# A vision tower on 8 cores: a shorter softplus in the scan, the skip as a matmul, the gate from PSUM, and work moved between four engines

## The chip, the cores and the metric

The program runs on 8 cores of one Trainium2 chip. Every core does the same work on its own 8 images; no core waits for another. The time is the device time of the slowest core in microseconds (us). Of one core, the text names these engines: TensorE (PE in the profile; its weight loads PEld), VectorE (DVE), ScalarE (ACT), GpSimd (POOL) and SyncE (SP), which issues the transfers.

## The reference

The tower makes tokens from patches, runs a bidirectional Mamba layer, a weighted mixture of experts, a mixing of Fourier modes and a last layer. The change touches the Mamba block alone (`x` is 197 tokens by 128; 256 inner channels, 16 states):

```python
dbc = xc @ xproj_w.T
dt = jax.nn.softplus(dbc[..., :r] @ dt_w.T + dt_b)
Bm = dbc[..., r:r + n]
Cm = dbc[..., r + n:]
A = -jnp.exp(A_log)
def step(h, inp):
    dt_t, B_t, C_t, x_t = inp
    dA = jnp.exp(dt_t[..., None] * A)
    h = dA * h + (dt_t * x_t)[..., None] * B_t[:, None, :]
    y = jnp.einsum('bdn,bn->bd', h, C_t)
    return (h, y)
...
y = jnp.moveaxis(ys, 0, 1) + xc * Dp
y = y * silu(z)
return y @ out_w.T
```

`softplus(x)` is computed as relu(x) + log(1 + e), with e = exp(-|x|). The logarithm is split at an edge: a polynomial in v = min(e, EDGE), plus the part of the logarithm past the edge, which is a relu of Ln.

## The kernel before

Channels lie on the 128 partitions, tokens along the free axis: a tile of two images is 394 columns, both halves of the 256 channels are 788. The Mamba layer is a row of 8 **units** (n, d): n = 0 to 3 is the pair of images, d the direction. A unit has 16 **steps** k, one for each state. In step k:

- ScalarE makes the decays, two exponentials of 394 columns for each state (`decay_early`, `decay_late`). Three banks of PSUM hold them in such a way that the late half of a state can be written only when the scan of the state before it has ended, and the early half when the one before that has. States 8 and 9, and in some units 1 and 2, are held in SBUF instead and are made earlier (`decay_sbuf`).
- GpSimd makes the drive of state k + 1 (`drive`, L1578), into a ring of four.
- VectorE scans state k (`scan`, L1671), then multiplies the scan of state k - 1 by C (`read_out`, L1682). C comes from a one-buffer bank that TensorE fills (`spread_c`, L1258) once the read-out before has ended.
- TensorE adds the product to y in PSUM with the identity (`add`, L1267).

Between these, each engine carries a fixed list of side work, at fixed steps: for the **following** unit the convolution (TensorE, steps 2 and 4, copied to SBUF by ScalarE at steps 3 and 5), the silus (ScalarE, step 6), the projections (step 7, 8) and the softplus (`project_act`, `project_dve`, `project_pool`, steps 8 to 14). For the unit **before** it the skip (VectorE, step 2), the gate (GpSimd, step 5), the output projection (TensorE, step 10), and the layer norms: squares and an inverse root on ScalarE (steps 11 and 12), the product on GpSimd (`norm`, L1593, step 13), and beside it in units (n, 0) a sum (L1605), in units (n, 1) a shift (L1598). The last product of the softplus is `dtx = dt * xc` on GpSimd (L417, step 14), from which drive 0 of the following unit is made; a reset of the first token (L419) frees its decays. After step 15 of units (n, 0) with n > 0, ScalarE switches its table and makes four gelus between TensorE's `up` matmuls.

Every engine takes its own list strictly in order. What stands in it was written out by hand; semaphores alone order the engines among each other. The first unit's projections lie in the token stage before the scans, and after unit (3, 1) the mixture of experts follows.

In the names of the rows, `scan` is the tile with dt, dtx, mag and v; `mb_rings` holds drives, scans and products; `mb_ps` is PSUM with the decays, C and y; `mb_conv_ps` holds the projections.

## Time and profile before

| | us |
|---|---|
| median of 3 runs | 714.28 (713.84 to 715.53) |
| the profiled execution | 714.1 |
| its span on the slowest core (2) | 712.3 |
| spans of the 8 cores | 706.5 to 712.3 |
| VectorE busy | 608.9 (85%) |
| TensorE busy | 539.9 (76%) |
| ScalarE busy | 407.2 (57%) |
| GpSimd busy | 377.6 (53%) |

The token stage lasts until about 101 us, the eight units from there to about 551 us, the mixture to about 650 us, the rest to the end. A line of a timeline gives the start, the duration and, in brackets, the time that the engine sat idle before it and what ended that. An instruction of VectorE or ScalarE starts some 0.08 us before the one ahead of it ends, so that a row of them takes a little less than its durations added.

### The profile page before, as it was taken

What the parts mean: (1) busy time and instruction counts of PE and PEld (TensorE: products, weight loads), DVE (VectorE), ACT (ScalarE), POOL (GpSimd) and SP (SyncE); (2) the same over time, 40 slices, a digit from 0 to 9 for tenths busy, and PEclk for the clock granted to TensorE, in tenths of its full rate; (3) what the DMA queues carried; (4) which work ended last, traced back from release to release, by engine and by line L of the source; (5) the groups of instructions that cost most, each with busy time, mean ns of one, the idle gap of its engine ahead of it and who ended that gap; (6) DMA issues with size and microseconds to landing.
All of it is one profiled execution on the core that took longest, in us unless ns stands there. A gap on an engine that the chain in (4) does not pass through costs nothing. (4 is left out here: it accounts for less than half of the span.)

```text
span 712.3 us, 7428 instructions; the slowest of 8 cores (706.5 to 712.3 us)
## 1 busy us (share of the span) xinstructions
PE 539.9 (76%) x2149; PEld 345.8 (49%) x2149; DVE 608.9 (85%) x844; ACT 407.2 (57%) x720; POOL 377.6 (53%) x271
## 2 busy tenths in 40 slices
PE   4858946758858859878859868859677888979846
PEld 4847723325325426435425434424334667868644
DVE  6999459999999998999997999999987677989812
ACT  4224645735746756755756765756723576765713
POOL 2634246468378388668469649648523434333101
PEclk9889988989989999979999999988979998999987
DMA  8610351410510510310410140230000940000031
GB/s 245 210 47 1 96 154 54 124 59 1 135 47 1 138 46 1 137 46 2 122 60 1 52 133 0 80 118 0 0 1 0 299 173 2 0 1 1 1 90 46
DMA packets 13415, 48.55 MB, mean 68 GB/s; under 512 B 1638, under 2 KB 5163, under 8 KB 12478
## 3 DMA queue, kind: packets, MB, share of 16 engines
q1 hardware_dynamic: 12238, 47.29, 21.7%
q10 hardware_dynamic: 1136, 0.79, 0.4%
q8 instruction: 17, 0.28, 0.2%
q14 instruction: 24, 0.20, 0.1%
HBM read 46.01 MB, written 2.06 MB: 67 GB/s over the span
## 5 line engine op out<-in xcount | busy, mean ns | idle before, releaser
L1578 POOL TENSOR_TENSOR mb_rings<-scan 128x788 f32<-128x788 f32 x128 | 228.6, 1801 | 74.4 <-DVE mb_rings L1671 68.4
L1267 PE MATMUL mb_ps<-mb_rings,ident 128*128 128x394 f32 x512 | 216.2, 548 | 3.2 <-DVE mb_yd L1691 2.9
L1671 DVE TENSOR_TENSOR_SCAN mb_rings<-mb_ps,mb_rings 128x788 f32<-128x788 f32 x106 | 189.9, 1792 | 12.0 <-ACT mb_ps L1412 11.7
L1412 ACT ACTIVATE mb_ps<-scan,neg_a 128x394 f32<-128x394 f32 x212 | 117.8, 583 | 130.9 <-DVE mb_rings L1671 130.7
L1267 PEld LDWEIGHTS mb_ps<-mb_rings,ident 128*128 128x128 f32 x512 | 105.0, 211 | 55.2 <-issue 18.1
L1258 PE MATMUL mb_ps<-mb_bc,sel 96*128 96x394 bf16 x128 | 46.3, 361 | 109.4 <-DVE mb_rings L1682 106.4
L1682 DVE TENSOR_TENSOR mb_rings<-mb_rings,mb_ps 128x788 f32<-128x788 f32 x128 | 121.5, 949 | 8.0 <-issue 4.5
L1258 PEld LDWEIGHTS mb_ps<-mb_bc,sel 96*128 96x128 bf16 x128 | 12.6, 98 | 173.7 <-DVE mb_rings L1682 163.6
L1083 POOL TENSOR_TENSOR ex_gl<-mb_rings,ex_gh 128x394 fp32r<-128x394 f32 x31 | 35.3, 1139 | 62.5 <-ACT ex_gh L1077 62.5
L1671 DVE TENSOR_TENSOR_SCAN mb_rings<-scan,mb_rings 128x788 f32<-128x788 f32 x22 | 49.5, 2252 | 0.0
L693 POOL TENSOR_TENSOR tk_pl<-tk_pix,tk_ph 128x392 fp32r<-128x392 f32 x24 | 25.2, 1057 | 41.8 <-ACT tk_ph L654 35.5
L1062 ACT ACTIVATE mb_rings<-mb_ps,cols 128x394 f32<-128x394 f32 x64 | 35.6, 585 | 11.1 <-PE mb_ps L1012 10.9
L412 POOL TENSOR_TENSOR mb_bc<-mb_rest,mb_part 32x394 bf16<-32x394 f32 x8 | 7.4, 926 | 55.0 <-ACT mb_part L394 45.8
L1077 ACT ACTIVATE ex_gh<-mb_rings 128x394 fp32r<-128x394 f32 x31 | 16.5, 531 | 28.8 <-DVE mb_rings L1114 28.5
L1110 DVE TENSOR_SCALAR ex_gh<-mb_rings,ew 128x197 fp32r<-128x197 f32 x48 | 24.6, 554 | 8.3 <-ACT mb_rings L1062 8.2
L1010 PE MATMUL mb_ps<-mb_xh,mb_wh 128*128 128x394 f32 x64 | 28.3, 442 | 2.3 <-ACT mb_rings L1062 2.2
L1010 PE MATMUL mb_conv_ps<-ex_gh,mb_wl 128*128 128x394 f32 x64 | 24.1, 377 | 7.7 <-DVE ex_gl L1118 6.1
L654 ACT ACTIVATE tk_ph<-tk_pix 128x392 fp32r<-128x392 f32 x24 | 12.2, 527 | 29.3 <-PE tk_tok_ps L570 28.7
L417 POOL TENSOR_TENSOR scan<-scan,mb_xc 128x788 f32<-128x788 f32 x8 | 14.8, 1846 | 24.0 <-DVE scan L454 24.0
L1412 ACT ACTIVATE scan<-scan,neg_a 128x394 f32<-128x394 f32 x44 | 25.3, 612 | 0.0
L2037 POOL TENSOR_TENSOR fi_res<-fi_res,h 128x394 f32<-128x394 f32 x3 | 3.1, 1022 | 40.2 <-DVE fi_res L2047 40.2
L1011 PE MATMUL mb_ps<-mb_xl,mb_wh 128*128 128x394 f32 x64 | 22.7, 354 | 0.0
(305 smaller groups left out, 1171.4 us busy)
## 6 DMA issues: line engine op xcount, KB each, us to landing
scan<-b_rows SPq DMA_DIRECT2D x32, 788.0 KB, 6.7
scan<-in_modes_w SPq DMA_DIRECT2D x4, 2048.0 KB
tk_pix<-in_pixels SPq DMA_DIRECT2D x4, 1176.0 KB, 9.4
mw<-in_moe_w SPq DMA_DIRECT2D x2, 1024.0 KB
scan<-in_tok_w SPq DMA_DIRECT2D x3, 384.0 KB, 6.3
mw<-in_taps SPq DMA_DIRECT2D x1, 1024.0 KB
out<-fi_res SPq DMA_DIRECT2D x4, 197.0 KB, 2.7
by_mode<-mx_rows SPq DMA_DIRECT2D x2, 256.0 KB, 2.7
```

The source lines that it names most:

```text
L693: nc.gpsimd.tensor_tensor(pl[:, c], pix[:, 1 - p, c], ph[:, c], ALU.subtract)\
L1010: nc.tensor.matmul(out, high, rows_h, start=first, stop=False)
L1011: nc.tensor.matmul(out, high, rows_l, start=False, stop=False)
L1062: nc.scalar.activation(g[:, (n * N + c) % HELD], up_ps(u), ACT.Gelu, bias=col(S, "moe_b1", c))\
L1083: nc.gpsimd.tensor_tensor(gl[:, (n * N + c) % HELD], g[:, (n * N + c) % HELD], gh[:, (n * N + c) % HELD], ALU.subtract).then_inc(s.low_p.s ...
L1110: ins = nc.vector.tensor_scalar(of(gh, c, b), of(g, c, b), weight(n, c, b), None, ALU.mult)
L1258: nc.tensor.matmul(c_ps[:, 0:T], S.sel[:, NS + k:NS + k + 1].to_broadcast([96, D]), bc[:, d], start=True, stop=True).then_inc(s.cb.sem, 1)
L1267: mm = nc.tensor.matmul(y_ps[:, half, 0:T], S.ident[:], hc[:, k % RING, half], start=(k == 0), stop=(k == NS - 1))
L1412: return nc.scalar.activation(out, dt[:, d, half], ACT.Exp, scale=S.neg_a[:, d, half, k:k + 1])
L1578: nc.gpsimd.tensor_tensor(db[:, k % RING], dtx[:, d], bs[:, k].unsqueeze(1).to_broadcast([P, 2, T]), ALU.mult).then_inc(s.db.sem, 1)
L1671: nc.vector.tensor_tensor_scan(hst[:, k % RING].rearrange("q h t -> q (h t)"), decays.place(S, (n, d, k)), db[:, k % RING].rearrange("q h ...
L1682: nc.vector.tensor_tensor(hc[:, k % RING], hst[:, k % RING], c_ps[:, 0:T].unsqueeze(1).to_broadcast([P, 2, T]), ALU.mult).then_inc(s.hc.se ...
```

## The change

Six edits in the Mamba layer:

1. The polynomial in v has degree 3 instead of 4 and is written as ((v·s + b)² + r)·v. ScalarE makes the square (`square_act`, step 12), VectorE the product, and the last multiply and add (step 13). The edge goes from 1/31 to 1/40. VectorE's five instructions with two tensor inputs become two.
2. The relu of the logarithm is a second Relu on ScalarE (step 11). Its sum with relu(x) is an addition on GpSimd (`merge`, step 12).
3. The bf16 cast of B and C goes from VectorE to ScalarE (step 8).
4. The skip is two matmuls of TensorE against a diagonal (`diag`), which start each unit's sum of y. The four diagonals are made by ScalarE ahead of the first unit.
5. The gate is one multiply of VectorE that reads y from PSUM (step 2); it replaces the two instructions of the skip there and the gate of GpSimd (step 5, and after the last unit).
6. Waits on `yd` become waits on `ys` or `yz`.

```diff
@@ project_act
+            act.wait_ge(s.cb.sem, s.cb.at(n - 1, NS * (d + 1)))
+            nc.scalar.activation(bc[:, d], M.A[0:96, 0:T], ACT.Copy).then_inc(s.bc1.sem, 1)
...
         elif k == 11:
             nc.scalar.activation(dt[:, d], dt[:, d], ACT.Relu).then_inc(s.softplus.sem, 1)
+            act.wait_ge(s.softplus.sem, s.softplus.at(n, 5 * d + 3))
+            nc.scalar.activation(mag[:], mag[:], ACT.Relu).then_inc(s.softplus.sem, 1)
...
+    def square_act(act, n, d):
+
+        act.wait_ge(s.poly.sem, s.poly.at(n, 2 * d + 1))
+        act.wait_ge(s.softplus.sem, s.softplus.at(n, 5 * d + 3))
+        nc.scalar.activation(dtx[:, d], v[:], ACT.Square, bias=S.log_shift[:]).then_inc(s.square.sem, 1)
@@ project_pool
-        if k == 13:
+        if k == 12:
+            pool.wait_ge(s.softplus.sem, s.softplus.at(n, 5 * d + 5))
+            nc.gpsimd.tensor_tensor(mag[:], mag[:], dt[:, d], ALU.add).then_inc(s.merge.sem, 1)
+        elif k == 13:
             pool.wait_ge(s.part2.sem, s.part2.at(n, d + 1))
@@ project_dve
-            dve.wait_ge(s.xp.sem, s.xp.at(n, d + 1))
-            dve.wait_ge(s.cb.sem, s.cb.at(n - 1, NS * (d + 1)))
-            nc.vector.tensor_copy(bc[:, d], M.A[0:96, 0:T]).then_inc(s.bc1.sem, 1)
             dve.wait_ge(s.bc1.sem, s.bc1.at(n, d + 1))
...
-            nc.vector.scalar_tensor_tensor(out=dtx[:, d], in0=v[:], scalar=-4.0 / 3.0, in1=v[:],
+        elif k == 13:
+            dve.wait_ge(s.square.sem, s.square.at(n, d + 1))
+            nc.vector.scalar_tensor_tensor(out=dtx[:, d], in0=dtx[:, d], scalar=LOG_REST, in1=v[:],
                                            op0=ALU.add, op1=ALU.mult).then_inc(s.poly.sem, 1)
-        elif k == 12:
-            dve.wait_ge(s.poly.sem, step(2))
-            nc.vector.scalar_tensor_tensor(out=dtx[:, d], in0=dtx[:, d], scalar=2.0, in1=v[:],
-                                           op0=ALU.add, op1=ALU.mult).then_inc(s.poly.sem, 1)
...
-            nc.vector.scalar_tensor_tensor(out=mag[:], in0=mag[:], scalar=0.0, in1=dt[:, d],
-                                           op0=ALU.max, op1=ALU.add).then_inc(s.poly.sem, 1)
-            dve.wait_ge(s.poly.sem, step(5))
-            nc.vector.scalar_tensor_tensor(out=dt[:, d], in0=dtx[:, d], scalar=-0.25, in1=mag[:],
+            dve.wait_ge(s.poly.sem, s.poly.at(n, 2 * d + 2))
+            dve.wait_ge(s.merge.sem, s.merge.at(n, d + 1))
+            nc.vector.scalar_tensor_tensor(out=dt[:, d], in0=dtx[:, d], scalar=LOG_SCALE, in1=mag[:],
                                            op0=ALU.mult, op1=ALU.add).then_inc(s.dt.sem, 1)
@@ TensorE, add
                 if k == 0:
-                    pe.wait_ge(s.yd.sem, s.yd.at(n, 2 * d))
+                    pe.wait_ge(s.yz.sem, s.yz.at(n, d))
+                    pe.wait_ge(diag_made.sem, 2 * d + 2)
+                    for half in range(2):
+                        nc.tensor.matmul(y_ps[:, half, 0:T], diag[:, 2 * d + half], xc[:, d, half], start=True,
+                                         stop=False)
@@ ScalarE, ahead of clear_edges and the first decays
+            for i in range(4):
+                nc.scalar.activation(diag[:, i], S.ident[:], ACT.Copy, scale=col(S, f"skip{i // 2}", i % 2))\
+                    .then_inc(diag_made.sem, 1)
@@ VectorE, skip becomes gate
                 dve.wait_ge(s.ys.sem, s.ys.at(n, NS * (d + 1)))
-                dve.wait_ge(s.yz.sem, s.yz.at(n, d))
...
+                dve.wait_ge(s.zs.sem, s.zs.at(n, 2 * d + 2))
+                y, z = (x.rearrange("q h (b t) -> q h b t", b=PAIR) for x in (y_ps[:, :, 0:T], zs[:, d]))
+                nc.vector.tensor_tensor(z, y[:, :, :, ::-1] if d else y, z, ALU.mult).then_inc(s.yz.sem, 1)
```

ScalarE, unit (1, 0), steps 10 to 12, before. `mb_ps<-scan,neg_a` are the decays, `scan<-scan` the softplus, `mb_cg` and `mb_sq` the norm of the unit before.

```order
L387 ACTIVATE scan<-scan,past_edge 128x788 [waits mb_softplus]
L1412 ACTIVATE mb_ps<-scan,neg_a 128x394 [waits mb_st] x2
L390 ACTIVATE scan<-scan 128x788
L1452 ACTIVATE mb_cg<-mb_conv_ps,g_half 128x394 [waits mb_nrmx,mb_nrmf,mb_cenb]
L1463 ACTIVATE mb_sq<-mb_conv_ps 128x394
L1412 ACTIVATE mb_ps<-scan,neg_a 128x394 [waits mb_st] x2
L394 ACTIVATE mb_part<-mb_rest 32x394 [waits mb_third,mb_res1]
L395 ACTIVATE mb_bc<-mb_rest 32x394
L1469 ACTIVATE mb_sq<-mb_conv_ps,eps 128x394 [waits mb_varb]
L1471 ACTIVATE mb_sq<-mb_sq 128x394 [waits mb_logb]
```

And now:

```order
L390 ACTIVATE scan<-scan,past_edge 128x788 [waits mb_softplus]
L1422 ACTIVATE mb_ps<-scan,neg_a 128x394 [waits mb_st] x2
L393 ACTIVATE scan<-scan 128x788
L395 ACTIVATE scan<-scan 128x788 [waits mb_softplus]
L1462 ACTIVATE mb_cg<-mb_conv_ps,g_half 128x394 [waits mb_nrmx,mb_nrmf,mb_cenb]
L1473 ACTIVATE mb_sq<-mb_conv_ps 128x394
L1422 ACTIVATE mb_ps<-scan,neg_a 128x394 [waits mb_st] x2
L406 ACTIVATE scan<-scan,log_shift 128x788 [waits mb_softplus,mb_poly]
L399 ACTIVATE mb_part<-mb_rest 32x394 [waits mb_third,mb_res1]
L400 ACTIVATE mb_bc<-mb_rest 32x394
L1479 ACTIVATE mb_sq<-mb_conv_ps,eps 128x394 [waits mb_varb]
L1481 ACTIVATE mb_sq<-mb_sq 128x394 [waits mb_logb]
```

Between Ln (`past_edge`) and the inverse root (the last row) stand two more instructions of 788 columns: the second Relu (L395) and the square (L406, which waits for VectorE's `min` by `mb_poly`).

GpSimd, unit (1, 0) from its drives of step 11 (`mb_rings<-scan`) to drive 0 of the next unit, before:

```order
L1578 TENSOR_TENSOR mb_rings<-scan 128x788 [waits mb_st,mb_b_in3] x3
L412 TENSOR_TENSOR mb_bc<-mb_rest,mb_part 32x394 [waits mb_db,mb_part2]
L1593 TENSOR_TENSOR mb_cg<-mb_cg,mb_sq 128x394 [waits mb_recb,mb_third]
L1605 TENSOR_TENSOR mb_h<-mb_cg 128x394 [waits mb_cenff,mb_nrmb,mb_shifted]
L1578 TENSOR_TENSOR mb_rings<-scan 128x788 [waits mb_st,mb_b_in3]
L417 TENSOR_TENSOR scan<-scan,mb_xc 128x788 [waits mb_dt]
L419 MEMSET scan 128x4 [waits mb_dtx]
L1578 TENSOR_TENSOR mb_rings<-scan 128x788 [waits mb_st,mb_b_in0,mb_dtx]
```

And now:

```order
L1593 TENSOR_TENSOR mb_rings<-scan 128x788 [waits mb_st,mb_b_in3] x2
L420 TENSOR_TENSOR scan<-scan 128x788 [waits mb_softplus]
L1593 TENSOR_TENSOR mb_rings<-scan 128x788 [waits mb_st,mb_b_in3]
L427 TENSOR_TENSOR mb_bc<-mb_rest,mb_part 32x394 [waits mb_db,mb_merge,mb_part2]
L1603 TENSOR_TENSOR mb_cg<-mb_cg,mb_sq 128x394 [waits mb_recb,mb_third]
L1615 TENSOR_TENSOR mb_h<-mb_cg 128x394 [waits mb_cenff,mb_nrmb,mb_shifted]
L1593 TENSOR_TENSOR mb_rings<-scan 128x788 [waits mb_st,mb_b_in3]
L432 TENSOR_TENSOR scan<-scan,mb_xc 128x788 [waits mb_dt]
L434 MEMSET scan 128x4 [waits mb_dtx]
L1593 TENSOR_TENSOR mb_rings<-scan 128x788 [waits mb_st,mb_b_in0,mb_dtx]
```

The last of the three drives that stood ahead of L412 (drive 14) now stands behind the addition (L420), which waits for ScalarE's second Relu.

TensorE, steps 0 and 1 of unit (1, 1), now (`mb_bc,sel` spreads C, `mb_rings,ident` adds a product):

```order
L1264 MATMUL mb_ps<-mb_bc,sel 128x394 [waits mb_hc,mb_third,mb_second]
L1277 MATMUL mb_ps<-mb_rings,ident 128x394 [waits mb_hc]
L1277 MATMUL mb_ps<-mb_rings,ident 128x394
L1264 MATMUL mb_ps<-mb_bc,sel 128x394 [waits mb_hc]
L1273 MATMUL mb_ps<-mb_xc,mb_diag 128x394 [waits mb_diag_made,mb_yz]
L1273 MATMUL mb_ps<-mb_xc,mb_diag 128x394
L1277 MATMUL mb_ps<-mb_rings,ident 128x394 [waits mb_hc]
L1277 MATMUL mb_ps<-mb_rings,ident 128x394
L1264 MATMUL mb_ps<-mb_bc,sel 128x394 [waits mb_hc]
```

Before, the two rows with `mb_diag` were not there, and the first add waited on `mb_yd`.

## Rows read from the trace of the kernel before

**Rows 1.** Section 1 of the page: busy us, share of the span, instructions.

```profile
PE 539.9 (76%) x2149; PEld 345.8 (49%) x2149; DVE 608.9 (85%) x844; ACT 407.2 (57%) x720; POOL 377.6 (53%) x271
```

**Rows 2.** The view of waits: engine, line, waited for; us, times, longest us.

```profile
POOL mb_bc L412 <- ACT mb_part L394: 45.8, 7, 6.6
```

**Rows 3.** Groups by line, VectorE: count | busy, mean ns | idle before.

```profile
L447 DVE SCALAR_TENSOR_TENSOR scan<-scan 128x788 f32<-128x788 f32 x8 | 13.2, 1646 | 0.3
...
L1691 DVE SCALAR_TENSOR_TENSOR mb_yd<-mb_xc,cols,mb_ps 128x394 f32<-128x394 f32 x16 | 9.3, 620 | 2.6 <-PE mb_ps L1267 2.6
...
L440 DVE SCALAR_TENSOR_TENSOR scan<-scan 128x788 f32<-128x788 f32 x8 | 7.8, 979 | 0.7 <-ACT scan L387 0.5
...
L428 DVE CAST mb_bc<-mb_conv_ps 96x394 bf16<-96x394 f32 x8 | 4.5, 556 | 0.1
```

**Rows 4.** Groups by line, ScalarE, same columns.

```profile
L342 ACT ACTIVATE mb_xc<-mb_conv_ps 128x394 f32<-128x394 f32 x14 | 7.0, 497 | 14.6 <-PE mb_conv_ps L270 14.6
...
L675 ACT ACTIVATE tk_wh<-tk_tok_ps 128x128 fp32r<-128x128 f32 x6 | 1.6, 277 | 6.5 <-PE tk_tok_ps L551 6.1
```

**Rows 5.** Timeline of ScalarE, unit (1,0): start us, us, what.

```profile
242.30 0.95 ACT L387 ACTIVATE scan<-scan,past_edge 128x788 f32<-128x788 f32 x1
...
244.19 0.85 ACT L390 ACTIVATE scan<-scan 128x788 f32<-128x788 f32 x1
...
249.89 0.53 ACT L1471 ACTIVATE mb_sq<-mb_sq 128x394 f32<-128x394 f32 x1
```

**Rows 6.** Timeline of VectorE, the same unit and the next one's start.

```profile
241.13 1.79 DVE L1671 TENSOR_TENSOR_SCAN mb_rings<-mb_ps,mb_rings 128x788 f32<-128x788 f32 x1
...
253.02 1.96 DVE L451 SCALAR_TENSOR_TENSOR scan<-scan 128x788 f32<-128x788 f32 x1
...
261.09 1.80 DVE L1671 TENSOR_TENSOR_SCAN mb_rings<-mb_ps,mb_rings 128x788 f32<-128x788 f32 x1
...
267.37 0.97 DVE L1682 TENSOR_TENSOR mb_rings<-mb_rings,mb_ps 128x788 f32<-128x788 f32 x1 [1.56 <-issue]
```

**Rows 7.** Timeline of GpSimd, the same unit.

```profile
248.76 0.93 POOL L412 TENSOR_TENSOR mb_bc<-mb_rest,mb_part 32x394 bf16<-32x394 f32 x1 [6.55 <-ACT mb_part L394]
250.56 0.89 POOL L1593 TENSOR_TENSOR mb_cg<-mb_cg,mb_sq 128x394 f32<-128x394 f32 x1 [0.87 <-ACT mb_sq L1471]
251.57 0.89 POOL L1605 TENSOR_TENSOR mb_h<-mb_cg 128x394 f32<-128x394 f32 x1
252.42 1.72 POOL L1578 TENSOR_TENSOR mb_rings<-scan 128x788 f32<-128x788 f32 x1
256.06 1.84 POOL L417 TENSOR_TENSOR scan<-scan,mb_xc 128x788 f32<-128x788 f32 x1 [1.93 <-DVE scan L454]
...
258.09 1.72 POOL L1578 TENSOR_TENSOR mb_rings<-scan 128x788 f32<-128x788 f32 x1
```

**Rows 8.** Timeline of GpSimd, end of unit (1,1).

```profile
314.90 1.28 POOL L1598 TENSOR_SCALAR mb_cg<-mb_cg,b_half 128x394 f32<-128x394 f32 x1
```

**Rows 9.** Timeline of VectorE, start of unit (2,0).

```profile
317.93 1.80 DVE L1671 TENSOR_TENSOR_SCAN mb_rings<-mb_ps,mb_rings 128x788 f32<-128x788 f32 x1
```

**Rows 10.** Timeline of ScalarE, step 3 of unit (1,1).

```profile
277.21 0.50 ACT L342 ACTIVATE mb_xc<-mb_conv_ps 128x394 f32<-128x394 f32 x1 [2.50 <-PE mb_conv_ps L270]
```

**Rows 11.** Timeline of TensorE, unit (1,0) step 13, unit (1,1) step 1.

```profile
253.41 2.83 PE L1267 MATMUL mb_ps<-mb_rings,ident 128*128 128x394 f32 x4
...
269.94 1.51 PE L1267 MATMUL mb_ps<-mb_rings,ident 128*128 128x394 f32 x4
```

**Rows 12.** Timeline of TensorE, end of the token stage.

```profile
89.61 0.93 PE L622 MATMUL tk_var_ps<-scan,mean 128*128 128x394 f32 x2 [0.59 <-ACT scan L660]
```

**Rows 13.** Timeline of VectorE, the first scan.

```profile
103.30 1.80 DVE L1671 TENSOR_TENSOR_SCAN mb_rings<-mb_ps,mb_rings 128x788 f32<-128x788 f32 x1 [2.30 <-ACT mb_ps L1412]
```

**Rows 14.** Timeline of TensorE, start of the mixture stage.

```profile
556.11 2.07 PE L1288 MATMUL mb_ps<-mb_zs,woc 128*128 128x394 f32 x4 [2.82 <-POOL mb_zs L1584]
```

**Rows 15.** Timeline of VectorE, start of the mixture stage.

```profile
552.28 3.81 DVE L1110 TENSOR_SCALAR ex_gh<-mb_rings,ew 128x197 fp32r<-128x197 f32 x2
```

59 lines of the change are left out of this document (24 added, 35 removed).

## The prediction, on record before the result was known

> **What bounds the kernel now.** I read the busy shares first. VectorE leads with 85% [rows 1], and over the eight units it is the engine that hardly rests: the others wait for its scans and products. So whatever leaves VectorE's list is worth its full length as long as nobody else becomes late; that is the question for the timelines. I then looked at what GpSimd does at the end of a unit, since dt, dtx and drive 0 of the next unit pass through it. In the view of waits it sat 45.8 us in 7 waits, up to 6.6 each, for ScalarE's `part2` at step 13 [rows 2]: a wide slack before, and the place where the change puts an addition and its new wait. The last timeline rows are the end of the units (n, 1), where the drive of the new unit ends just when VectorE asks for it: the shift starts at 314.90, lasts 1.28 and is followed by a drive of 1.72, which comes to 317.9, and scan 0 starts at 317.93 [rows 7, 8, 9]. There GpSimd has no slack to give.
>
> **What VectorE gives up.** For each of the 7 units whose softplus lies beside scans: the cast 0.56, three of the five two-input instructions, one of them the slow 1.65 and two of 0.98 [rows 3], and two skips of 0.62 against one gate. No row shows a multiply of 788 columns from PSUM with y reversed. The nearest are the two skips together, 1.24, with the same reversal and bank, and the two-input instruction of 0.98; I take 0.98. That is 0.56 + 1.65 + 1.96 + 0.26 = 4.4 us per unit, 31 us for seven, if all of it reached the end. I do not think that it does; three places take it back.
>
> **The chain through GpSimd, unit (1, 0).** Step 8: ScalarE now casts B and C (0.50, as a copy of 394 columns from PSUM [rows 4]) after its copy of the ranks, and VectorE's subtraction waits for it. In the timeline ScalarE reaches that point at about the time at which VectorE's own cast began, so VectorE wins nothing there and I count it 0.4 late (bounds 0 and 0.8). Steps 10 to 12: Ln starts at 242.30 and the Relu at 244.19 [rows 5], after two decays. The second Relu is 0.85 more, so its result stands at 244.19 + 0.85 + 0.85 + 0.4 = 246.3. Behind it GpSimd has, in order: the addition, not in the trace; the nearest is the product of the same form, two inputs of 788 in the scan tile, 1.84 (bounds 1.72 and 1.88, drive and old gate); drive 14, 1.72; `third`, 0.93 [rows 7]. That ends at 246.3 + 1.85 + 1.72 + 0.93 = 250.8. The norm needs the inverse root, which ended at 249.89 + 0.53 = 250.42 [rows 5]. It now has the second Relu and the square ahead of it (0.85 each) and starts 0.4 later; an idle spell of about 1.1 of ScalarE in between goes: 251.4. Then norm 0.89, sum 0.89, drive 15 1.72, dtx 1.84, reset 0.1, drive 0 1.72 [rows 7]: 7.2, which gives 258.6.
>
> One thing is still missing. At 253.02 VectorE's two-input instruction took 1.96 where its like take 0.98 [rows 3, 6]: GpSimd's drive ran from 252.42 to 254.14 [rows 7], and 254.14 plus 0.98 is about where it ended. The slow 1.65 of L447 is the same against `third`. So these two never run together. Now both of VectorE's remaining ones fall into a row of GpSimd work without gaps, and GpSimd waits for them in turn: between 0.98 and 1.96 more. I take 1.4: drive 0 is ready at 260.0. VectorE by itself would reach scan 0 some 3 us earlier (from the end of scan 11, through two scans and products, `min` and two instructions, to scan 15 and its product). Before, scan 0 started at 261.09 [rows 6].
>
> The Trainium skill says in "SBUF — State Buffer", section "Who interferes with whom", that a VectorE instruction with two inputs in SBUF and a GpSimd instruction that reads SBUF lock each other out for the whole instruction, whichever came first. By that rule the chain bears the two instructions in full when both come first and GpSimd stands behind them; were there no lock at all, it would be 1.4 shorter in each unit and the forecast some 8 us lower. The trace agrees with the lock by the 1.96 above.
>
> **What the units gain.** Scan 0 is 261.1 - 260.0 = 1.1 earlier. But product 0 of the next unit waited 1.56 us at 267.37 anyway [rows 6]: ahead of it TensorE stands in `up` behind the gelus, and these behind ScalarE's decays after scan 15. That path counts from the end of scan 15, which I place at 258.1, before 260.3. So (1, 0), (2, 0) and (3, 0) gain 2.1 each: 6.3. Units (n, 1): instead of the sum of 0.89 stands the shift of 1.28, behind dtx, where there was no slack. The same addition of terms puts scan 0 at 317.8 against 317.93 [rows 9]; the product and scan after it, which waited about 1.0 for the norm's matmul, no longer do: 1.1 each for (1, 1) and (2, 1), 2.2. Unit (0, 1) lacks that norm: 0.3. Unit (0, 0) has no norm at all, so there the second instruction against drive 15 decides: 1.0 to 2.4, I take 1.7. Sum 10.5.
>
> **The diagonal.** Two matmuls of 394 columns are what one add costs, four rows of 1.51 in all, about 1.33 from start to start; behind an idle spell of TensorE, at the lower clock, the same four rows took 2.83 [rows 11]. They stand ahead of the first add of a unit. In units (n, 0) TensorE idled about 1 us there, and the gate ends 0.26 earlier: nothing. In (1, 1) and (2, 1) TensorE is late already: ScalarE waited 2.50 for the convolution at 277.21 [rows 10], and scan 5 behind it. So 1.25 lost in each, 2.5. In (3, 1) there is no convolution, and nothing is lost. Bounds: 0 and 2 x 2.7.
>
> **Start and end.** In the token stage ScalarE has the second Relu and the square (0.85 each) ahead of the squares that TensorE's variance waits for at 89.61 [rows 12]; behind that stands a convolution of 5 us and then the last image: 1.7 lost. The three instructions that VectorE saves there win nothing, as it idled. Four copies of 128 columns for the diagonals are 0.28 each, 0.19 from start to start, ahead of the first decays, for which scan 0 waited [rows 4, 13]: 0.75 lost (bounds 0.7 and 1.1). At the end the gate of GpSimd goes. TensorE waited 2.82 for it at 556.11 and ran at half clock behind it, and VectorE's first instruction took 3.81 against GpSimd's row [rows 14, 15]. VectorE wins 1.9 (GpSimd's gate), TensorE 2.8 and up to 4.3 with the clock; the mixture is bound by TensorE, I take 2.5.
>
> **Sum**: 10.5 - 2.5 - 1.7 - 0.75 + 2.5 = 8.05 us. The profiled execution took 714.1 (span 712.3 and 1.8 around it) and lies 0.2 from the median of 714.28, so the forecast is 714.1 - 8.05 = 706.
>
> **The rivals.**
> - VectorE stays the bound. Then each of the 7 units gains about 3.1 (the 4.4 less the cast, which becomes a wait, and the gate's 0.26, which the convolution swallows), 21.7 in place of 10.5: 695. For it: GpSimd is busy 53% only [rows 1] and has 45.8 us of waiting [rows 2]. Against it: the waiting lies ahead of the new addition, not behind it. It needs the addition to start about 2 us earlier than I place it.
> - Slower: ScalarE becomes the bound at steps 11 and 12. Its list between Ln and the inverse root grows by 1.7, with 0.5 more at step 8, while VectorE's grows shorter, so decays come late, and each late decay moves the scan, and the Relu behind it, and the addition behind that. From the Relu to scan 0 there is no slack at all: each us by which its result is later than 246.3 in the unit's time costs 7 us in seven units. The point at which the change loses is 8.05 / 7 = 1.15 us. At 2 us it is 714.1 + 14 - 8 = 720. For it: my slack for scan 13's late decay is already negative by about 0.6. Against it: ScalarE idled 1.1 in that stretch and after it [rows 5], and 57% busy [rows 1].
> - No change to be told: the chain is 1 us longer than I have it, by the lock and by the diagonal in stretches of half clock: 713. For it: units (n, 1) have a gain of 0.1 at scan 0. Against it: the ends of units (n, 0) have 2.
>
> **How the numbers follow.** The forecast 0.52, VectorE the bound 0.23, slower 0.13, no change 0.12. What a measurement here can tell from no change is about 0.3%, 2.1 us: 712.1 to 716.4 counts as the same. The forecast's own range is 700 to 711, from 1 us either way in each of five units. The whole range reaches from 694, the first rival, to 714. Faster 0.77, same 0.11, slower 0.12.
>
> **What would show it.** In the profile after, GpSimd's wait of 6.5 at step 13 is a wait of 4 or 5 at step 12 ahead of the addition; VectorE has a new idle group before L1678, released by GpSimd's drives, of 0.5 to 2 us for each unit's scan 0, and a wait of about 1 us for ScalarE before its subtraction at step 8. The remaining two-input instructions take well over 0.98 on average. In (1, 1) and (2, 1) scan 5 starts later from the gate by about 1.3. The first scan starts 2.4 later than 103.30. If there is no idle time before scan 0 from GpSimd, the first rival is right and the step that fails is the chain. If the idle time is large and released by ScalarE's decays, the second is. The forecast is wrong, too, if the gate from PSUM takes much more than 1.24, or if the addition is not near 1.85.

## The result, and the profile after

| | before | after |
|---|---|---|
| median of four runs, us | 714.89 (713.84 to 715.53) | 707.05 (706.21 to 707.92) |
| ratio, 95% interval | | 0.9895 (0.988 to 0.9909) |
| span of the slowest core in the profiled execution | 712.3 | 705.7 |
| VectorE / TensorE / ScalarE / GpSimd busy | 608.9 / 539.9 / 407.2 / 377.6 | 584.4 / 550.3 / 424.4 / 386.2 |

The change makes the kernel 7.8 us faster. The forecast was 706 in a range of 694 to 714. In some executions the cores of one die ran at a lower granted clock and longer, so kernels are compared below by their undisturbed cores, those with a granted clock of 0.90 or more, over all executions.

The first part of the page after shows what left VectorE and where it went; it answers to [rows 1].

```profile
span 705.7 us, 7474 instructions; the slowest of 8 cores (702.7 to 705.7 us)
PE 550.3 (78%) x2181; PEld 353.9 (50%) x2181; DVE 584.4 (83%) x805; ACT 424.4 (60%) x748; POOL 386.2 (55%) x271
```

VectorE lost 24.5 us of work and the span 6.6. That is the theme of this case: most of what VectorE gave up did not reach the end.

A number of the busy table does not say where time was won. For that I took the start of each unit's scan 0 from VectorE's timeline, and made of it the time from one unit to the next. Medians over the eight cores, in us. The forecast's terms stand in the unit in which they fall; the gain of a product 0 belongs to the unit that it opens. The 4.7 from the last scan to its product hardly changes and stands in no row:

| stretch | before | after | difference | forecast | softplus half alone |
|---|---|---|---|---|---|
| to the first scan | 104.4 | 107.1 | +2.7 | +2.45 | 106.1 |
| unit (0,0) | 53.6 | 52.1 | -1.5 | -1.7 | 51.5 |
| (0,1) | 51.7 | 51.5 | -0.2 | -0.3 | 51.5 |
| (1,0) | 52.5 | 51.1 | -1.4 | -1.1 | 50.9 |
| (1,1) | 57.3 | 57.0 | -0.3 | +0.15 | 56.4 |
| (2,0) | 53.5 | 51.3 | -2.2 | -2.1 | 51.3 |
| (2,1) | 56.7 | 56.9 | +0.2 | +0.15 | 56.3 |
| (3,0) | 53.8 | 51.3 | -2.5 | -2.1 | 51.3 |
| (3,1), to its last scan | 59.5 | 60.6 | +1.1 | -1.0 | 59.9 |
| from the last scan's product to the end | 161.8 | 160.0 | -1.8 | -2.5 | 161.3 |

One row is plainly wrong, (3,1). The rest lie within 0.7 us. The stretches add up to -5.9, where the forecast's add up to -8.05.

Now the end of unit (1,0), the stretch on which the forecast rested. This is core 2, the core of the rows of before. First ScalarE's timeline after (start us, us, what; in brackets the idle time ahead and what ended it), the counterpart of [rows 5]:

```profile
246.77 0.84 ACT L395 ACTIVATE scan<-scan 128x788 f32<-128x788 f32 x1
...
249.40 0.94 ACT L406 ACTIVATE scan<-scan,log_shift 128x788 f32<-128x788 f32 x1
...
252.10 0.53 ACT L1481 ACTIVATE mb_sq<-mb_sq 128x394 f32<-128x394 f32 x1
...
259.20 1.62 ACT L1422 ACTIVATE mb_ps<-scan,neg_a 128x394 f32<-128x394 f32 x3 [2.09 <-POOL scan L434]
```

GpSimd's timeline of the same stretch, the counterpart of [rows 7]:

```profile
247.69 1.86 POOL L420 TENSOR_TENSOR scan<-scan 128x788 f32<-128x788 f32 x1 [6.22 <-ACT scan L395]
249.51 1.74 POOL L1593 TENSOR_TENSOR mb_rings<-scan 128x788 f32<-128x788 f32 x1
251.41 0.93 POOL L427 TENSOR_TENSOR mb_bc<-mb_rest,mb_part 32x394 bf16<-32x394 f32 x1 [0.17 <-POOL mb_rings L1593]
253.06 0.88 POOL L1603 TENSOR_TENSOR mb_cg<-mb_cg,mb_sq 128x394 f32<-128x394 f32 x1 [0.72 <-ACT mb_sq L1481]
254.07 1.44 POOL L1615 TENSOR_TENSOR mb_h<-mb_cg 128x394 f32<-128x394 f32 x1
255.48 1.71 POOL L1593 TENSOR_TENSOR mb_rings<-scan 128x788 f32<-128x788 f32 x1
257.15 1.85 POOL L432 TENSOR_TENSOR scan<-scan,mb_xc 128x788 f32<-128x788 f32 x1
...
259.18 1.72 POOL L1593 TENSOR_TENSOR mb_rings<-scan 128x788 f32<-128x788 f32 x1
...
261.84 8.25 POOL L1593 TENSOR_TENSOR mb_rings<-scan 128x788 f32<-128x788 f32 x4
```

VectorE's timeline, from scan 0 of (1,0) to step 5 of (1,1), and the router in (3,1); [rows 6] are its counterpart:

```profile
210.06 1.80 DVE L1678 TENSOR_TENSOR_SCAN mb_rings<-mb_ps,mb_rings 128x788 f32<-128x788 f32 x1 [1.45 <-POOL mb_rings L1593]
...
251.67 1.50 DVE L451 SCALAR_TENSOR_TENSOR scan<-scan 128x788 f32<-128x788 f32 x1
253.21 1.57 DVE L455 SCALAR_TENSOR_TENSOR scan<-scan 128x788 f32<-128x788 f32 x1
...
260.93 1.80 DVE L1678 TENSOR_TENSOR_SCAN mb_rings<-mb_ps,mb_rings 128x788 f32<-128x788 f32 x1 [1.01 <-POOL mb_rings L1593]
...
263.60 3.29 DVE L1678 TENSOR_TENSOR_SCAN mb_rings<-scan,mb_rings 128x788 f32<-128x788 f32 x1
...
267.99 0.98 DVE L1697 TENSOR_TENSOR mb_zs<-mb_ps,mb_zs 128x788 f32<-128x788 f32 x1 [0.23 <-PE mb_ps L1277]
268.88 2.86 DVE L1678 TENSOR_TENSOR_SCAN mb_rings<-scan,mb_rings 128x788 f32<-128x788 f32 x1
...
281.05 1.80 DVE L1678 TENSOR_TENSOR_SCAN mb_rings<-mb_ps,mb_rings 128x788 f32<-128x788 f32 x1 [2.05 <-ACT mb_ps L1422]
...
490.08 0.16 DVE L926 TENSOR_SCALAR ex_rt_eq<-mb_conv_ps 4x11 f32<-4x11 f32 x1 [1.96 <-PE mb_conv_ps L889]
```

And before, the same places that stand in no row above, first VectorE's and last GpSimd's:

```profile
208.59 1.80 DVE L1671 TENSOR_TENSOR_SCAN mb_rings<-mb_ps,mb_rings 128x788 f32<-128x788 f32 x1
...
263.67 2.14 DVE L1671 TENSOR_TENSOR_SCAN mb_rings<-scan,mb_rings 128x788 f32<-128x788 f32 x1
...
268.64 1.16 DVE L1691 SCALAR_TENSOR_TENSOR mb_yd<-mb_xc,cols,mb_ps 128x394 f32<-128x394 f32 x2 [0.30 <-PE mb_ps L1267]
...
280.40 1.80 DVE L1671 TENSOR_TENSOR_SCAN mb_rings<-mb_ps,mb_rings 128x788 f32<-128x788 f32 x1 [2.05 <-ACT mb_ps L1412]
...
260.74 8.26 POOL L1578 TENSOR_TENSOR mb_rings<-scan 128x788 f32<-128x788 f32 x4
```

The unit starts 1.5 us later (210.06 against 208.59). Counted from there the row comes as forecast up to the root. The second Relu ends at 247.6, forecast 246.3 + 1.5 = 247.8. `third` ends at 252.3, forecast 252.3. The root ends at 252.6, forecast 252.9. Then the two engines take turns: `third`, L451, norm, L455, sum. Each of VectorE's two is about 0.55 longer than 0.98 and GpSimd's sum is 0.55 longer than 0.89. Scan 0 waits 1.01 for drive 0.

The groups of VectorE by line, core 2 (count | busy, mean ns | idle before), the counterpart of [rows 3]:

```profile
L1678 DVE TENSOR_TENSOR_SCAN mb_rings<-mb_ps,mb_rings 128x788 f32<-128x788 f32 x106 | 189.8, 1791 | 22.9 <-ACT mb_ps L1422 14.2 <-POOL mb_rings L1593 8.4
...
L1678 DVE TENSOR_TENSOR_SCAN mb_rings<-scan,mb_rings 128x788 f32<-128x788 f32 x22 | 51.5, 2341 | 0.0
...
L455 DVE SCALAR_TENSOR_TENSOR scan<-scan 128x788 f32<-128x788 f32 x8 | 12.9, 1610 | 0.3
L451 DVE SCALAR_TENSOR_TENSOR scan<-scan 128x788 f32<-128x788 f32 x8 | 11.7, 1460 | 2.8 <-ACT scan L406 2.8
L1697 DVE TENSOR_TENSOR mb_zs<-mb_ps,mb_zs 128x788 f32<-128x788 f32 x8 | 7.8, 975 | 2.4 <-PE mb_ps L1277 2.4
L444 DVE TENSOR_TENSOR mb_rest<-mb_conv_ps,mb_bc 96x394 f32<-96x394 f32 x8 | 4.5, 565 | 7.2 <-ACT mb_bc L379 7.2
```

The gate from PSUM takes 0.975, the 0.98 that was taken for it. The two remaining two-input instructions take 1.46 and 1.61. The subtraction L444 waits 7.2 us in all for ScalarE's cast, about 0.9 a unit, where the cast itself had taken 0.56. And 8.4 us of idle time ahead of scans is released by GpSimd's drives: 7.4 ahead of scan 0 in seven units, 1.0 ahead of a scan 5.

### The profile page after: what moved, and what is told of

It is laid out like the page before. It is cut to its first block and busy times, and to the rows that moved or that the text cites. A ratio compares the mean times of both kernels' runs of the same rounds, so it can differ in the third digit from the quotient of the medians.

```text
span 705.7 us, 7474 instructions; the slowest of 8 cores (702.7 to 705.7 us)
## 1 busy us (share of the span) xinstructions
PE 550.3 (78%) x2181; PEld 353.9 (50%) x2181; DVE 584.4 (83%) x805; ACT 424.4 (60%) x748; POOL 386.2 (55%) x271
## 5 line engine op out<-in xcount | busy, mean ns | idle before, releaser
L1277 PEld LDWEIGHTS mb_ps<-mb_rings,ident 128*128 128x128 f32 x512 | 106.5, 213 | 55.1 <-issue 22.1
L1087 POOL TENSOR_TENSOR ex_gl<-mb_rings,ex_gh 128x394 fp32r<-128x394 f32 x31 | 35.7, 1153 | 61.7 <-ACT ex_gh L1081 53.8
L1678 DVE TENSOR_TENSOR_SCAN mb_rings<-scan,mb_rings 128x788 f32<-128x788 f32 x22 | 51.5, 2341 | 0.0
L420 POOL TENSOR_TENSOR scan<-scan 128x788 f32<-128x788 f32 x8 | 14.9, 1857 | 59.5 <-ACT scan L395 59.5
L1015 PE MATMUL mb_conv_ps<-ex_gl,mb_wl 128*128 128x394 f32 x64 | 23.0, 359 | 0.0
L1016 PE MATMUL mb_conv_ps<-ex_gh,mw_low 128*128 128x394 f32 x64 | 22.9, 358 | 0.0
```

The lines of the kernel that those rows point to most:

```text
L1015: nc.tensor.matmul(out, high, rows_l, start=False, stop=False)
L1087: nc.gpsimd.tensor_tensor(gl[:, (n * N + c) % HELD], g[:, (n * N + c) % HELD], gh[:, (n * N + c) % HELD], ALU.subtract).then_inc(s.low_p.s ...
L1277: mm = nc.tensor.matmul(y_ps[:, half, 0:T], S.ident[:], hc[:, k % RING, half], start=False, stop=(k == NS - 1))
L1678: nc.vector.tensor_tensor_scan(hst[:, k % RING].rearrange("q h t -> q (h t)"), decays.place(S, (n, d, k)), db[:, k % RING].rearrange("q h ...
```

## The experiments

Each kernel is given by the median span of its undisturbed cores, in us. The kernel before has 710.5; it lay between 709.6 and 710.8 on the four chips used, so a difference of about 1 us between two kernels is not settled by this measure, and where it matters the units are compared as well.

| kernel | median span of undisturbed cores |
|---|---|
| before | 709.6 to 710.8 |
| changed | 703.8 |
| drive 14 ahead of the addition | 705.7 |
| relu and sum on VectorE | 706.8 |
| no diagonal | 699.3 |
| shift late | 703.7 |
| root first | 701.9 |
| cast on VectorE | 702.2 |
| six edits | 701.7 |
| skip and gate alone, on the kernel before | 714.2 |
| softplus half alone | 702.7 |
| root first, and sum on VectorE | 708.0 |
| softplus half, root first, cast on VectorE | 699.9 |
| the same with the shift late | 699.7 |

### Is it the addition? Drive 14 ahead of it

```diff
@@ project_pool
-        if k == 12:
+        if k == 13:
             pool.wait_ge(s.softplus.sem, s.softplus.at(n, 5 * d + 5))
             nc.gpsimd.tensor_tensor(mag[:], mag[:], dt[:, d], ALU.add).then_inc(s.merge.sem, 1)
-        elif k == 13:
```

> GpSimd makes drive 14 ahead of the addition instead of behind it (the addition moves to step 13); nothing else. Theory A (the end of a unit is a chain through ScalarE's inverse root and GpSimd's norm, drive 15, dtx and drive 0): behind the addition and `third` the norm waits for the inverse root anyway, 0.7 us in unit (1, 0), so the 1.72 us taken out ahead of it are only traded for waiting. Little is gained: 0 in the six units with a norm, up to 1 us in unit (0, 0). Time 706 to 707 where the changed kernel has 707.05. Theory B (the addition and what stands behind it on GpSimd is the bound by itself): 1.7 us in each of seven units, 695 to 698.

Measured: 721.41 beside 721.99 of the kernel before, ratio 0.9989 (0.9903 to 1.0075); undisturbed cores 705.7, which is 1.9 more than the changed kernel. Theory B is out; theory A had the sign of nothing gained, but not the loss. Units (1,1) and (2,1) took 58.5 on most cores (changed: 57.0 and 56.9), (0,0) 52.5, and scan 0 of units (n,0) waits 2.3 for GpSimd instead of 1.4. VectorE's timeline on core 4, end of (1,0):

```profile
255.05 0.98 DVE L454 SCALAR_TENSOR_TENSOR scan<-scan 128x788 f32<-128x788 f32 x1
...
259.49 1.80 DVE L1677 TENSOR_TENSOR_SCAN mb_rings<-mb_ps,mb_rings 128x788 f32<-128x788 f32 x1 [0.89 <-POOL mb_rings L1592]
...
263.19 1.80 DVE L1677 TENSOR_TENSOR_SCAN mb_rings<-mb_ps,mb_rings 128x788 f32<-128x788 f32 x1 [1.04 <-POOL mb_rings L1592]
```

The last two-input instruction takes its bare 0.98 now, and what it saved comes back as a wait of 0.89 for drive 15, ahead of the same wait for drive 0. So it is not the addition's place that decides.

### The addition taken from GpSimd

ScalarE's second Relu and GpSimd's addition become one instruction of VectorE at step 13:

```diff
@@ project_dve
         elif k == 13:
...
+            dve.wait_ge(s.softplus.sem, s.softplus.at(n, 4 * d + 4))
+            nc.vector.scalar_tensor_tensor(out=mag[:], in0=mag[:], scalar=0.0, in1=dt[:, d],
+                                           op0=ALU.max, op1=ALU.add).then_inc(s.merge.sem, 1)
```

> The relu of the logarithm and its sum with relu(x) are one VectorE instruction again, as in the kernel before; the second Relu and GpSimd's addition go. The rest of the change stays. Theory A: VectorE has 0.98 us more per unit, but the inverse root comes 0.85 earlier and GpSimd has no wait and no addition at step 12, so scan 0 of the next unit comes 1 to 2 us earlier in each of seven units, and the token stage is 0.85 shorter: 694 to 700. Theory V (VectorE's list is the bound after all): 0.98 x 7 = 7 us more, less 0.85: 712 to 714.

Measured: ratio 0.9947 (0.9876 to 1.0018), undisturbed cores 706.8: no gain on the changed kernel, a loss of up to 3 us. Both theories missed. The waits of scan 0 are the very same, 1.46, 1.01 and 1.39 in three units, though 1.86 us had left GpSimd's row. GpSimd on core 0, end of (1,0):

```profile
253.39 1.59 POOL L1600 TENSOR_TENSOR mb_cg<-mb_cg,mb_sq 128x394 f32<-128x394 f32 x1 [0.87 <-ACT mb_sq L1478]
```

The norm still waits 0.87 for the inverse root. So I took the root to be what bounds the chain, and moved it.

### The root ahead of the square

ScalarE's inverse root goes ahead of the square and `part2` (step 12), GpSimd's norm and half sum ahead of `third` (step 13).

```diff
@@ ScalarE, step 12
+                    if (n, d) != units[0] and k == 12:
+                        a, e = preceding(n, d)
+                        inverse_root(LN_F + e, a)
                     if ahead and k == 12:
                         M.square_act(act, *following(n, d))
```

> The changed kernel with two instructions moved forward in each unit but the first: ScalarE's inverse root stands ahead of the square and of the second half of the gate at step 12, and GpSimd's norm (with the half sum) stands ahead of the third step of softplus's chain at step 13. Theory A (the release of the sum, and with it drive 15, the reset and drive 0, hangs on the inverse root, which comes behind the square): the wait of 0.7 us that the norm has for the root goes, the norm runs ahead of third, and scan 0 comes 0.7 to 1.5 us sooner in six units; 698 to 703 us against 707 of the changed kernel. Rival B (the chain is set by VectorE's polynomial and its sum, which come after the square that now waits 0.7 us longer): the sum comes as late as before, scan 0 still waits 1.0 to 1.5, and the time is 706 to 709. Rival C: the reduction whose root this is comes so late that ScalarE stands still in front of it, square and all: 2 us more per unit, 715 or over.

Measured: ratio 0.9888 (0.9865 to 0.9911), undisturbed cores 701.9: 1.9 less than the changed kernel. But the units win 0.2 at most each and (1,0) loses 0.3, where theory A had 0.7 to 1.5 in six of them: rival B is right about the wait of scan 0. Two thirds of the 1.9 lie ahead of the units and behind them, where nothing was moved. GpSimd on core 0:

```profile
248.60 1.87 POOL L420 TENSOR_TENSOR scan<-scan 128x788 f32<-128x788 f32 x1 [6.22 <-ACT scan L395]
250.43 1.71 POOL L1594 TENSOR_TENSOR mb_rings<-scan 128x788 f32<-128x788 f32 x1
252.11 0.88 POOL L1604 TENSOR_TENSOR mb_cg<-mb_cg,mb_sq 128x394 f32<-128x394 f32 x1
253.12 1.45 POOL L1616 TENSOR_TENSOR mb_h<-mb_cg 128x394 f32<-128x394 f32 x1
254.64 1.54 POOL L427 TENSOR_TENSOR mb_bc<-mb_rest,mb_part 32x394 bf16<-32x394 f32 x1
256.26 1.72 POOL L1594 TENSOR_TENSOR mb_rings<-scan 128x788 f32<-128x788 f32 x1
```

and VectorE:

```profile
253.86 1.54 DVE L455 SCALAR_TENSOR_TENSOR scan<-scan 128x788 f32<-128x788 f32 x1
...
261.72 1.80 DVE L1681 TENSOR_TENSOR_SCAN mb_rings<-mb_ps,mb_rings 128x788 f32<-128x788 f32 x1 [1.04 <-POOL mb_rings L1594]
```

No wait for a root any more, no gap of note in GpSimd's row from the addition on, and scan 0 waits 1.04 as ever. So the root by itself was not the bound either. What this kernel has in common with the changed one is what lies behind the end of VectorE's last two-input instruction: one piece of GpSimd's side work of which 0.7 to 0.8 is left, then drive 15, dtx, the reset and drive 0.

### Both at once

The two edits above, root first and relu and sum on VectorE, in one kernel: this was to tell GpSimd's row from VectorE's list.

> The changed kernel with ScalarE's root and GpSimd's norm moved forward, as in the kernel with the root first, and with the relu of the logarithm and its sum back on VectorE as one instruction (as in the kernel with the sum on VectorE, where alone it won nothing). With the root first GpSimd's row from the addition to drive 0 had no gap, and scan 0 waited as long as before. Theory R (GpSimd's row bounds the end of a unit once the root is early, and the root does as long as it is late): only both edits together shorten it; the wait of scan 0 for drive 0, 1.46, 1.01 and 1.39, falls under 0.3 and each of six units is 0.5 to 1.0 shorter than with the root first: spans of 696 to 698 against 701 to 702. Rival (VectorE's third two-input instruction, 0.98 plus its lock, takes back what GpSimd gives): scan 0 no longer waits, and the spans are 701 to 703 all the same.

Measured: ratio 1.0018 (0.9983 to 1.0053), undisturbed cores 708.0; the three executions in which all cores were undisturbed took 710.4 to 710.8. The wait of scan 0 for GpSimd falls to 0.17 or less, as theory R said, and the kernel is 6 us slower than with the root first, so theory R's time is wrong, and the rival's is too. VectorE's timeline, core 0:

```profile
253.08 1.66 DVE L448 SCALAR_TENSOR_TENSOR scan<-scan 128x788 f32<-128x788 f32 x1
254.84 1.52 DVE L452 SCALAR_TENSOR_TENSOR scan<-scan 128x788 f32<-128x788 f32 x1
...
261.67 1.80 DVE L1678 TENSOR_TENSOR_SCAN mb_rings<-mb_ps,mb_rings 128x788 f32<-128x788 f32 x1 [0.16 <-POOL mb_rings L1591]
```

GpSimd's drive 15 on the same core:

```profile
255.60 2.33 POOL L1591 TENSOR_TENSOR mb_rings<-scan 128x788 f32<-128x788 f32 x1
```

Here is a ledger, unit (1,0) in each kernel, from the timelines of these cores: the end of VectorE's last two-input instruction, the start of scan 0 behind it, and the time between.

| kernel | end of it | scan 0 | between | left on GpSimd behind it |
|---|---|---|---|---|
| changed | 254.78 | 260.93 | 6.15 | rest of the sum, drive 15, dtx, drive 0 |
| relu and sum on VectorE | 255.82 | 261.98 | 6.16 | rest of the sum, the same three |
| root first | 255.40 | 261.72 | 6.32 | rest of `third`, the same three |
| drive 14 first | 256.03 | 263.19 | 7.16 | rest of the norm, the sum, the same three |
| both at once | 256.36 | 261.67 | 5.31 | the same three |

VectorE itself needs 5.10 from there to scan 0, for two scans and two products; so it is at six of the seven starts of a unit in the kernel before. So GpSimd's part of the end is what its list still has when VectorE's last two-input instruction ends.

That the lock holds GpSimd back until then can be read from the durations. The GpSimd instruction that overlaps VectorE's last two-input instruction ends after it by its own bare duration less 0.15, whichever it is: the sum (0.89 bare) by 0.73, the norm (0.88) by 0.74, `third` (0.93) by 0.78, drive 15 (1.72) by 1.57. At the starts of (1,1), (2,1) and (3,1), on cores 0, 2 and 4 of the changed kernel and of eleven of the twelve kernels of the experiments, these values return within 0.02; the skip and gate alone has no such overlap. `dtx` reads what that VectorE instruction writes, but it starts 2.4 later (257.15 against 254.78), so this need does not hold it.

And the moment itself is set by VectorE's own list: in "both at once" a third such instruction (the 1.66) puts it off. Counted from scan 0 of the unit, drive 0 ends at 50.56 against 50.76 with the sum on VectorE alone, and VectorE's last two-input instruction at 45.29 against 44.63: the wait of scan 0 went mainly because VectorE came later, not because GpSimd came sooner. In units (2,0) and (3,0) the product of step 0 then waits 0.60 for TensorE's C and scan 1 0.41 for its decays, and in (1,1) the product of step 1 waits 0.76 and that of step 4 1.66; in the changed kernel only the last of these waits, 1.12. These three units are 1.1 to 1.8 longer than with the root first.

### The shift moved away

The shift (L1608) of units (n, 1) goes to step 1 of the next unit; by the ledger it is the piece in the way.

```diff
@@ GpSimd
-                    elif k == 14 and d == 1 and n < G - 1:
-                        shift_f(n)
+                    if k == 1 and d == 0 and n:
+                        shift_f(n - 1)
```

> GpSimd's shift of 1.28 us at the end of units (n, 1) moves from ahead of drive 0 of the next unit to its step 1, behind drive 2. Theory A: scan 0 of units (1, 0), (2, 0) and (3, 0) comes up to 1.3 us earlier, since in the changed kernel it waits 1.38 and 1.46 for GpSimd's drive in (2, 0) and (1, 0): 703 to 704. Theory V or ScalarE as the bound: no change, 707.

Measured: ratio 0.9888 (0.9816 to 0.996); undisturbed cores 703.7, so in sum nothing is gained on 703.8. (0,1) takes 50.2 (changed: 51.5), (1,1) 56.1 on six cores (57.0) and (2,1) 55.9 (56.9), as theory A had it, but (2,0) takes 52.0 to 53.3 (51.3) and (3,0) 53.3 on seven cores (51.3). VectorE, core 0, unit (3,0):

```profile
423.95 1.80 DVE L1678 TENSOR_TENSOR_SCAN mb_rings<-mb_ps,mb_rings 128x788 f32<-128x788 f32 x1 [0.45 <-ACT mb_ps L1422]
...
435.29 0.97 DVE L1689 TENSOR_TENSOR mb_rings<-mb_rings,mb_ps 128x788 f32<-128x788 f32 x1 [0.60 <-PE mb_ps L1264]
```

Scan 0 of units (n,0) no longer waits 1.4 for GpSimd, as the ledger says, and waits of TensorE and ScalarE take its place in the next unit.

### The cast on VectorE

```diff
@@ project_dve, step 8; the cast of ScalarE goes
+            dve.wait_ge(s.xp.sem, s.xp.at(n, d + 1))
+            dve.wait_ge(s.cb.sem, s.cb.at(n - 1, NS * (d + 1)))
+            nc.vector.tensor_copy(bc[:, d], M.A[0:96, 0:T]).then_inc(s.bc1.sem, 1)
```

> The changed kernel with the cast of B and C given back to VectorE at step 8, nothing else moved. The wait of VectorE for it (0.89 us in each of seven units, 1.30 and 1.45 in the later ones) goes, and the cast of 0.56 us comes back. Theory A (VectorE is bound from step 0 to step 13, so that its own time counts): 0.3 to 0.8 us less per unit, 703 to 705 us. Rival B (what VectorE gains at step 8 it waits at scan 13 or at scan 0 for ScalarE and GpSimd): 706.5 to 708. Rival C (the cast was the better on ScalarE, since VectorE's reading of PSUM costs it more than its mean): 709 or over.

Measured: ratio 0.9888 (0.9805 to 0.9972), undisturbed cores 702.2: 1.6 less than the changed kernel. (0,0) to (1,0) and (2,0), (3,0) gain 0.4 to 0.6 each, the lower end of theory A; (1,1) loses 0.8 (57.8), where a product at step 4 waits 1.66, and (2,1) and (3,1) 0.5 and 0.4. The units together win 0.5 and the rest lies outside them, so that the cast was better on VectorE holds for five units and is not settled for the whole.

### The two halves

First the skip and the gate alone, on the kernel before:

```diff
@@ TensorE, add
-                    pe.wait_ge(s.yd.sem, s.yd.at(n, 2 * d))
+                    pe.wait_ge(s.yz.sem, s.yz.at(n, d))
+                    pe.wait_ge(diag_made.sem, 2 * d + 2)
+                    for half in range(2):
+                        nc.tensor.matmul(y_ps[:, half, 0:T], diag[:, 2 * d + half], xc[:, d, half], start=True,
+                                         stop=False)
@@ VectorE, step 2
-                        skip(*preceding(n, d))
+                        gate(*preceding(n, d))
```

> The kernel before with only one half of the change: the skip by diagonals on TensorE and the gate read from PSUM by VectorE; softplus, its order and the cast of B and C are those of before. By the terms: the four diagonals ahead of the first scan +0.75; the diagonals' matmuls in the units about +4 in all (the kernel without them was 4 us shorter than the changed one); against it the shorter list of VectorE, 0.3 us per unit where VectorE is bound (-2), and the end, where the skip leaves the chain of the last products (-2 to -2.5): 713 to 717 against 714.9 before. If this half carries the gain it is 708 to 711, and if it only costs, 718 or over.

Measured: ratio 1.0117 (1.0088 to 1.0147): slower. Undisturbed cores 714.2, 3.5 above the kernel before on the same chip; it is the first outcome. TensorE on core 0, step 1 of (2,1):

```profile
385.13 0.33 PE L1260 MATMUL mb_ps<-mb_bc,sel 96*128 96x394 bf16 x1
385.30 1.49 PE L1269 MATMUL mb_ps<-mb_xc,mb_diag 128*128 128x394 f32 x4
...
389.27 0.33 PE L1260 MATMUL mb_ps<-mb_bc,sel 96*128 96x394 bf16 x1
```

From one C to the next TensorE takes 4.14, at the same place before 2.85. The products of VectorE, by line, on this core:

```profile
L1683 DVE TENSOR_TENSOR mb_rings<-mb_rings,mb_ps 128x788 f32<-128x788 f32 x128 | 121.6, 950 | 12.9 <-issue 7.9 <-DVE mb_rings L1672 2.5 <-PE mb_ps L1260 2.4
```

They waited 7.3 in the kernel before and wait 12.9 here. Nearly all of the difference is in the products of steps 3 and 4 of units (1,1) to (3,0), 7.4 in place of 1.9: the diagonal stands ahead of a C that VectorE wants.

The other half: the changed kernel with the old skip and gate.

```diff
@@ VectorE, step 2; GpSimd's gate at step 5 is back too
-                nc.vector.tensor_tensor(z, y[:, :, :, ::-1] if d else y, z, ALU.mult).then_inc(s.yz.sem, 1)
+                    nc.vector.scalar_tensor_tensor(out=out[:, :, ::-1] if d else out, in0=images(xc[:, d, half]),
+                                                   scalar=col(S, f"skip{d}", half),
+                                                   in1=images(y_ps[:, half, 0:T]),
+                                                   op0=ALU.mult, op1=ALU.add).then_inc(s.yd.sem, 1)
```

> The changed kernel with the other half of the change undone: the skip is again two instructions of VectorE at step 2 and the gate one of GpSimd at step 5; the cubic softplus, the second Relu, the addition and ScalarE's cast stay. The kernel with the skip and gate alone was slower than before: its undisturbed cores had spans of 711 to 716, against 709 to 711 of the kernel before. Theory S (the two halves add): before to changed is -7 on undisturbed cores, the skip half is +4, so the softplus half is -11: spans of 699 to 700, better than the changed kernel's 703 to 704. Theory T (the halves need each other: GpSimd's gate back at step 5 and VectorE's 0.26 us per unit push the scans that were late already, and the end loses 2.5): 704 to 707.

Measured: 705.45 (705.3 to 705.82), ratio 0.9881 (0.9867 to 0.9895); undisturbed cores 702.7. It lies between theory S (699 to 700) and T (704 to 707). So the halves do not add up (-8 and +3.5 against -6.7 together), but the order is plain: the softplus half brings the gain. That the skip and gate give about 1 us of it back beside it is less sure, as the two ratios to the kernel before, 0.9881 and 0.9895, have overlapping intervals; by the table of stretches the softplus half alone is shorter by 1.0 at the start and by 2.7 in the units, and longer by 1.3 at the end. What the shorter polynomial brings by itself was not run. VectorE's row at the router, unit (3,1), core 0:

```profile
487.55 0.16 DVE L926 TENSOR_SCALAR ex_rt_eq<-mb_conv_ps 4x11 f32<-4x11 f32 x1 [0.56 <-PE mb_conv_ps L889]
```

### No diagonal

The two matmuls of `diag` are left out, and so is the skip's part of y; all else is the changed kernel.

```diff
@@ TensorE, add
-                    pe.wait_ge(diag_made.sem, 2 * d + 2)
-                    for half in range(2):
-                        nc.tensor.matmul(y_ps[:, half, 0:T], diag[:, 2 * d + half], xc[:, d, half], start=True,
-                                         stop=False)
```

> The two diagonal matmuls at each unit's first add are left out, so y lacks its skip; the four diagonals are still made. Theory A (they cost where TensorE is late): 1.3 us in (1, 1) and in (2, 1) through the convolution, and 1 to 2 in (3, 1), where in the trace of the changed kernel VectorE waits 1.96 for the router's matmul behind them; nothing in the other units: 702.5 to 703.5. Theory C (they hide in TensorE's idle time, and (3, 1) is longer for another reason): 706.5 to 707.5.

Measured: ratio 0.9926 (0.9873 to 0.9979), undisturbed cores 699.3, 4.5 under the changed kernel, where the forecast had 2.5 for the diagonal. It is theory A, with a smaller cost in (1,1) and (2,1) and some in the units where it had none: 0.6 in (0,0), (1,1) and (2,1), 0.4 in (1,0), 0.2 in the three others and 1.4 in (3,1). The same row of VectorE, core 0:

```profile
486.79 0.16 DVE L926 TENSOR_SCALAR ex_rt_eq<-mb_conv_ps 4x11 f32<-4x11 f32 x1 [0.61 <-PE mb_conv_ps L889]
```

### Combinations

Six edits on the changed kernel: root and norm first, cast on VectorE and shift late, as above, and these two:

```diff
@@ project_pool
-        elif k == 13:
+        elif k == 15:
             pool.wait_ge(s.part2.sem, s.part2.at(n, d + 1))
@@ GpSimd, step 1 of the first unit; ScalarE's four copies go
+                            nc.gpsimd.tensor_scalar(diag[:, i], S.ident[:], col(S, f"skip{i // 2}", i % 2), None, ALU.mult)\
+                                .then_inc(diag_made.sem, 1)
```

> Six edits on the changed kernel at once: root and norm moved forward as in the kernel with the root first; the cast of B and C on VectorE; the shift of the forward stream moved to step 1 of the next unit; the third step of softplus's chain moved behind drive 0, to step 15; and the four diagonals made by GpSimd at step 1 of the first unit in place of ScalarE ahead of it. If the terms add (0.7 to 1.5 us per unit for the root, 0.3 to 0.8 for the cast, about 0.5 for the shift in three units, 0.75 once for the diagonals): 692 to 699 us. If the end of the units is set by one chain that each of them only shortens in part: 699 to 704. If the late third makes its reader wait, or drive 1 behind it: above 706.

Measured: ratio 0.9865 (0.9843 to 0.9886), undisturbed cores 701.7, the second outcome. The first scan comes 0.7 to 1.6 sooner and (0,0) takes 1.6 more, a lock of 1.40 at its L459 among it. Units (1,0) take 49.4, but the late shift's cost in (2,0) and (3,0) is there as well.

Then the softplus half with root first and cast on VectorE, both as above:

> The softplus half alone with the two moves that helped the changed kernel a little: ScalarE's root and GpSimd's norm forward, and the cast of B and C on VectorE. If the terms add to those of the softplus half alone (0.2 per unit for the root, 0.3 to 0.5 for the cast): 1.5 to 3 us under that kernel, 697 to 699 if theory S of it holds. If GpSimd's row bounds scan 0 as before, the cast's gain goes into a longer wait at scan 0: within 1 us of that kernel.

Measured: undisturbed cores 699.9, 2.8 under the softplus half alone, 3.9 under the changed kernel; it is the first outcome, on the base of 702.7. Its two executions in which all cores were undisturbed took 702.90 and 704.43; the ratio, 0.9908 (0.9876 to 0.994), does not show the gain, the units do: together they take 2.8 less than in the softplus half alone. And with the shift late:

> The kernel of the softplus half with root, norm and cast moved, whose undisturbed cores had spans of 698 to 701, and with the shift of the forward stream at step 1 of the next unit in place of step 14, ahead of drive 15's product. If the terms add (the shift moved alone took 1.3 off unit (0,1) and 1.0 off (1,1) and (2,1), and put 0.8 to 2.0 on (2,0) and (3,0)): 0 to 1 us in sum, 697 to 700. If what it put on (2,0) and (3,0) came from TensorE's diagonals, which are gone here, 694 to 697. If GpSimd's move lets TensorE fall behind at step 0 of the (n,0) units as in the kernel with root and sum, 700 to 703.

Measured: median 705.3 (702.42 to 706.9), ratio 0.9878 (0.9857 to 0.99), undisturbed cores 699.7: no change, the first outcome. VectorE, core 0, shows the ledger at work where the shift had stood:

```profile
205.74 1.80 DVE L1681 TENSOR_TENSOR_SCAN mb_rings<-mb_ps,mb_rings 128x788 f32<-128x788 f32 x1 [0.17 <-POOL mb_rings L1586]
```

(0,1) takes 49.6 against 50.9, but the end after the last scan is 163.9 against 161.3, and I have not found why.

## Why the prediction was right, and where it was not

**The sum.** Forecast -8.05, measured -7.8 at the medians and -6.6 in the profiled spans. The size is right in part by luck: the stretches of the profiled execution add up to -5.9 only, with 2.1 lost in (3,1) and 0.7 at the end against gains of 0.1 to 0.5 beyond the forecast in four units.

**The chain through GpSimd: right in its stations, with the lock too large.** Every station up to the root came within 0.3 us of its forecast once the later start of the unit is added. The lock was to cost GpSimd 1.4 and cost it 0.55 at the sum, with 0.4 between the root's end and the norm beside it: drive 0 was there at 260.90, forecast 260.0 + 1.5. VectorE by itself was to be there some 3 us earlier, and waits 1.01 only: its two instructions are held 1.1 by the lock, scan 13 waits 0.41, and drive 0 is 0.6 early. Units (1,0), (2,0) and (3,0) are 0.1 to 0.4 better than forecast. And I spoke of the chain as a row that begins with the addition. The experiments say otherwise: with the addition later, gone, or the root earlier, the wait of scan 0 stays. VectorE's last two-input instruction ties the two lists together, as the ledger shows.

The Trainium skill says in "SBUF — State Buffer", section "Who interferes with whom", that whoever issues first gets the shared ports for the whole instruction and the other blocks fully. The rows agree: L451 starts at 251.67, `third` ends at 252.34, and 252.34 + 0.98 is 253.3, within 0.15 of the end of L451; L455 behind the norm is the same.

**Product 0: half right.** It no longer waits in (1,1), but the gate comes only 7.06 after scan 0 (267.99 - 260.93), before 7.55 (268.64 - 261.09). So 0.5 of the 1.0 was kept. The rest went into scan 1, which took 3.29 in place of 2.14. It reads its decays from SBUF, and four drives of GpSimd run back to back there in both kernels (8.26 and 8.25). At 1.72 for each, which is an estimate, a drive had half a microsecond to go when the scan began before, and now it had only just begun; the scan ends its bare 1.78, less about 0.15, after that drive. I had not counted where in GpSimd's row it would fall. That the path counted from the end of scan 15 and in fact from the reset (ScalarE's 2.09 behind L434) cost nothing, as the two ended 0.12 apart (259.05 and 259.17).

**The diagonal: right in (1,1) and (2,1), mis-sized in all, wrong in (3,1).** From gate to scan 5 it is 281.05 - 267.99 = 13.06, before 280.40 - 268.64 = 11.76: the 1.3 that was forecast. Later in those units half of it is won back, so that 0.6 of it is in the unit's time. But the kernel without it is 4.5 shorter, not 2.5. The step that failed is "in (3,1) there is no convolution, and nothing is lost". There stands the router instead. Its matmul is behind the diagonal in TensorE's list and VectorE waits for it, 1.96 with the diagonal, 0.56 and 0.61 in the two kernels without. Of the 2.1 by which (3,1) is worse than forecast this is 1.4. The unit does win its 1.0 at the front (on core 0 scan 2 starts 7.9 after scan 0, before 8.9), and a second router step, step 10, waits 0.77 where it did not before; that wait is in the softplus half alone too, so I take it that the router's own chain bounds this unit; no run shows it.

**The start: right, 2.7 for 2.45, the copies too small.** The softplus half alone starts 1.7 later than before, the token stage's term, though single cores differ by up to 2. The rest, 1.0, is the four copies (0.75): the first scan waits 3.45 for ScalarE with them, in the changed kernel and with the skip and gate alone, and 2.28 in the softplus half, 2.30 before. The four take 1.28 in ScalarE's row (L1548, core 2): they multiply by a column of factors, which the copy of 0.28 that I took for them [rows 4] does not.

**The end: 1.8 for 2.5.** The stretch differs by 3 to 4 us between cores of one execution, before and after, so that how much of it is the gate's is not settled; the softplus half alone has 0.5 of it.

**Step 8: right in sign.** I counted 0.4 late and a wait of about 1; it waits 0.89, and taking the cast back wins 0.4 to 0.6 in each of five units.

**What would show it.** GpSimd's wait moved to step 12 but is 6.2 long, not 4 or 5. My 4 or 5 counted from the end of drive 14, 33.6 after the unit's scan 0 before. But drive 14 now stands behind the addition, so the wait begins at the end of drive 13, 31.4 after scan 0 (241.47 - 210.06). The idle group before scan 0 by GpSimd is there, 7.4 us in all, 0.16 to 1.46 a unit. The two-input instructions are at 1.46 and 1.61.

**The rivals.** "VectorE stays the bound" needed no wait at scan 0, and there is one in seven units. "ScalarE becomes the bound" needed decays to come late: scan 13 waits 0.4 in six of the eight units, no more.

## What to carry to other kernels

When two engines exclude each other, as VectorE's two-input instructions and GpSimd's did here, the last excluded instruction of the one can fix the phase of both: ask what the other still has in its list behind that moment, and move that away; making its row start earlier won nothing here. Work given to an idle engine is paid for at the places where that engine is waited for, even if it idles on average, so look for every such place in every unit, the odd last one first. Time the halves of a change apart: one of them can carry all the gain and the other cost some of it.

## What the hardware showed unexpectedly

A scan that reads its decays from SBUF takes 1.78 by itself, 2.73 where one drive of GpSimd (1.72) starts 0.65 ahead of it, and 3.29 and 2.86 where drives follow each other without a gap; the 22 such scans average 2.34, and the 106 scans that read decays from PSUM 1.79. The Trainium skill ("SBUF — State Buffer", "Who interferes with whom") says that a VectorE instruction with two inputs in SBUF contends with a GpSimd instruction that reads SBUF; by these numbers the scan is one of them. GpSimd's subtraction on 32 partitions is held as long as the large ones are: 1.54 beside a two-input instruction, 0.93 without.
